# Split weights and both slots of the first product's halves, each at an offset of its own within a 128-byte line

### What is the reference?

```python
# layer 0: relation-weighted messages, summed per target node
x = _layernorm(x + _L0_gnn_ref(x, src, dst, edge_type_8, ...))
# layer 1
ei   = jnp.concatenate([x[src], edge_attr], axis=-1)      # 80000 x (256 + 64)
core = jnp.maximum(ei @ W1 + b1, 0.0) @ W2 + b2
gate = jax.nn.sigmoid(ei @ Wg + bg)
agg  = jax.ops.segment_sum(gate * core, dst, num_segments=2500)
out  = _layernorm(agg + x) * gamma + beta
x    = _layernorm(x + out)
```

### What was edited?

A helper gives each of the eight tiles a room of its own that is 32 words (128 bytes) longer than the tile, and takes the tile a given number of words behind the room's start. `we_hi`, `we_lo`, `w2_hi`, `w2_lo` stand 4, 12, 0 and 28 words in; the two slots of `h_hi` 0 and 24, those of `h_lo` 4 and 20. `h_hi` and `h_lo` become lists of two tiles. `edge_r` keeps its declaration; its place shifts by whole multiples of 128 bytes with the rooms ahead of it. The instructions stay the same but for addresses.

```diff
@@ -20,6 +20,7 @@
 DRAIN0 = 12
 BEAT0 = 12
 WIN = 32
+LINE = 32
 NODE_TILE = 125
 EPS = 1e-5
 SPILLED = (1, 3, 5, 7, 9)
@@ -62,6 +63,11 @@
         def sb(name, shape, dt=F32):
             return ctx.enter_context(nc.sbuf_tensor(name, shape, dt))
 
+        def sb_behind(name, words, before):
+
+            room = sb(name, [P, words + LINE], F32R)
+            return room[:, before:before + words]
+
         def sem(name):
             return ctx.enter_context(nc.semaphore(name))
 
@@ -93,11 +99,11 @@
         wx = sb("wx", [P, C, 2 * D])
         bx_bc = sb("bx_bc", [P, 2 * D])
         we = sb("we", [P, 2 * D])
-        we_hi = sb("we_hi", [P, 2 * D], F32R)
-        we_lo = sb("we_lo", [P, 2 * D], F32R)
+        we_hi = sb_behind("we_hi", 2 * D, 4)
+        we_lo = sb_behind("we_lo", 2 * D, 12)
         w2 = sb("w2", [P, C, D])
-        w2_hi = sb("w2_hi", [P, C, D], F32R)
-        w2_lo = sb("w2_lo", [P, C, D], F32R)
+        w2_hi = sb_behind("w2_hi", C * D, 0).rearrange("p (c d) -> p c d", c=C)
+        w2_lo = sb_behind("w2_lo", C * D, 28).rearrange("p (c d) -> p c d", c=C)
         b2_bc = sb("b2_bc", [P, D])
         gamma_bc = sb("gamma_bc", [P, D])
         beta_bc = sb("beta_bc", [P, D])
@@ -141,8 +147,8 @@
             z0_s = sb0("z0_s", [P, 2, WIDE * D])
         edge_f = sb("edge_f", [DE, 2, GE])
         edge_r = sb("edge_r", [P, 2, GE], F32R)
-        h_hi = sb("h_hi", [P, 2, C, 2 * P], F32R)
-        h_lo = sb("h_lo", [P, 2, C, 2 * P], F32R)
+        h_hi = [sb_behind(f"h_hi{h}", C * 2 * P, at).rearrange("p (c e) -> p c e", c=C) for h, at in ((0, 0), (1, 24))]
+        h_lo = [sb_behind(f"h_lo{h}", C * 2 * P, at).rearrange("p (c e) -> p c e", c=C) for h, at in ((0, 4), (1, 20))]
         msg = sb("msg", [P, QUAD * GROUP, D])
         hot1 = sb("hot1", [P, QUAD, GROUP, WIN])
         sum_rows = sb("sum_rows", [P, D])
@@ -672,7 +678,7 @@
                         act.wait_ge(turned, u + 1)
                         if not (static(u) and u < 2):
                             act.wait_ge(core_ready, u - 1)
-                        act.activation(h_hi[:, ten % 2, :, 0:width_of(u) * P], pre_turned(u, ten),
+                        act.activation(h_hi[ten % 2][:, :, 0:width_of(u) * P], pre_turned(u, ten),
                                        ACT.Relu).then_inc(hi_ready, 1)
                     if windows == 1 and (at := quad_at(k, i, 3)):
                         s, groups = at
@@ -945,8 +951,8 @@
                     for j in range(width_of(u)):
                         to = bank[4 + ten % 2][:, j * D:(j + 1) * D]
                         for c in range(C):
-                            hi = h_hi[:, ten % 2, c, j * P:(j + 1) * P]
-                            lo = h_lo[:, ten % 2, c, j * P:(j + 1) * P]
+                            hi = h_hi[ten % 2][:, c, j * P:(j + 1) * P]
+                            lo = h_lo[ten % 2][:, c, j * P:(j + 1) * P]
                             pe.matmul(to, hi, w2_hi[:, c, :], start=False, stop=False, skip_group_check=True)
                             pe.matmul(to, hi, w2_lo[:, c, :], start=False, stop=False, skip_group_check=True)
                             last = pe.matmul(to, lo, w2_hi[:, c, :], start=False, stop=(c == C - 1),
@@ -1341,8 +1347,8 @@
                         u, ten, it = at
                         dve.wait_ge(hi_ready, u + 1)
                         half, wide = ten % 2, width_of(u) * P
-                        dve.scalar_tensor_tensor(out=h_lo[:, half, :, 0:wide], in0=pre_turned(u, ten), scalar=0.0,
-                                                 in1=h_hi[:, half, :, 0:wide].bitcast(F32), op0=ALU.max,
+                        dve.scalar_tensor_tensor(out=h_lo[half][:, :, 0:wide], in0=pre_turned(u, ten), scalar=0.0,
+                                                 in1=h_hi[half][:, :, 0:wide].bitcast(F32), op0=ALU.max,
                                                  op1=ALU.subtract).then_inc(lo_ready, 1)
                     if at := group_at(k, i, -3, 0):
                         split_lo(at[0], at[1] % 2)
```

### What did one profiled run look like?

One profiled execution on the slowest core, in us unless ns is written; L12 is line 12 of the kernel. 1 busy time (PEld: TensorE's weight loads), 2 busy tenths in 40 slices (PEclk: granted clock), 3 DMA queues, 4 the chain that ended last, 5 costly groups with the idle time before them and its releaser, 6 DMA issues.

```text
span 1772.3 us, 40026 instructions
## 1 busy us (share of the span) xinstructions
PE 1502.3 (85%) x12004; PEld 1384.6 (78%) x12004; DVE 1340.1 (76%) x2828; ACT 763.7 (43%) x1307; POOL 1243.9 (70%) x1257
## 2 busy tenths in 40 slices
PE   4587587767766876777799999999999999999996
PEld 4576476666666766666799999999999999999996
DVE  7567576657675666674678888888889888888886
ACT  3000000000000000000566777777787888888885
POOL 7777777777777777774677776667666676666661
PEclk9789898989988887999899999999999999999998
DMA  6556556556565565564798888888888887888871
GB/s 201 160 170 191 158 175 182 167 170 184 168 178 175 176 185 161 177 186 136 237 283 258 259 268 252 270 253 265 250 266 259 252 263 246 257 248 257 247 233 52
DMA packets 200741, 375.46 MB, mean 212 GB/s; under 512 B 71458, under 2 KB 91503, under 8 KB 200659
## 3 DMA queue, kind: packets, MB, share of 16 engines
q0 software_dynamic: 80000, 245.84, 46.3%
q1 hardware_dynamic: 104232, 112.86, 20.4%
q10 hardware_dynamic: 16426, 15.82, 3.2%
HBM read 324.82 MB, written 49.56 MB: 211 GB/s over the span
## 4 chain that ended last, share of the span: by engine, by line
PE 38%; POOL 30%; issue 16%; DVE 8%; DMA 4%; ACT 3%; DVEq 1%; POOLq 0%; SPq 0%; ACTq 0%
POOL x_rows L494 29%; PE bank L950 6%; PE bank L952 6%; PE bank L918 6%; PE bank L951 6%; PE bank L936 5%; DMA x_rows<-in_x,src_slot 2%; PE bank L889 2%; PE bank L811 2%; DVE msg L1322 2%; PE bank L925 1%; PE bank L924 1%; DVE edge_r L1246 1%; DVE h_lo L1344 1%; ACT L684 1%
## 5 line engine op out<-in xcount | busy, mean ns | idle before, releaser
L509 POOL DMA_INDIRECT rows<-node_table,src_slot x625 | 616.1, 986 | 299.3 <-issue 174.8
L494 POOL DMA_INDIRECT x_rows<-in_x,src_slot x625 | 624.9, 1000 | 192.7 <-issue 188.6
L811 PE MATMUL bank<-whot,x_rows 128*128 128x128 f32 x2500 | 370.6, 314 | 224.2 <-DMA x_rows<-in_x,src_slot 193.0
L811 PEld LDWEIGHTS bank<-whot,x_rows 128*128 128x128 f32 x2500 | 351.9, 226 | 253.3 <-issue 173.8
L950 PE MATMUL bank<-w_hi,h_hi 128*128 128x256 f32 x1250 | 349.0, 279 | 6.9 <-ACT bank L689 6.9
L952 PE MATMUL bank<-w_hi,h_lo 128*128 128x256 f32 x1250 | 347.2, 278 | 0.0
L951 PE MATMUL bank<-w_lo,h_hi 128*128 128x256 f32 x1250 | 346.9, 277 | 0.0
L950 PEld LDWEIGHTS bank<-w_hi,h_hi 128*128 128x128 f32 x1250 | 234.8, 188 | 10.0 <-issue 9.9
L1344 DVE SCALAR_TENSOR_TENSOR h_lo<-bank,h_hi 128x512 fp32r<-128x512 f32 x313 | 214.1, 684 | 33.1 <-ACT h_hi L675 30.9
L1322 DVE TENSOR_TENSOR msg<-rows,bank 128x512 f32<-128x512 f32 x313 | 212.0, 677 | 33.4 <-PE bank L889 30.9
L952 PEld LDWEIGHTS bank<-w_hi,h_lo 128*128 128x128 f32 x1250 | 234.9, 188 | 0.0
(11 more groups left out here) (107 smaller groups left out, 2329.1 us busy)
## 6 DMA issues: line engine op xcount, KB each, us to landing
edge_gates<-z_s SPq DMA_DIRECT2D x150, 256.0 KB
z_s<-edge_gates SPq DMA_DIRECT2D x150, 256.0 KB, 4.4
edge_f<-in_edge_T SPq DMA_DIRECT2D x125, 160.0 KB
x_rows<-in_x,src_slot POOLq DMA_INDIRECT x625
rows<-node_table,src_slot POOLq DMA_INDIRECT x625, 5.0
e_f<-in_edge_spilled_T SPq DMA_DIRECT2D x150, 64.0 KB
node_table<-table_s ACTq DMA_DIRECT2D x20, 250.0 KB
src_slot<-in_src SPq DMA_DIRECT2D x250, 2.5 KB
```

What stands on the lines that cost most here:

```text
L494: pool.indirect_dma_start(out=x_rows[:, q * GROUP + j, :], out_offset=None, in_=x, in_offset=bass.IndirectOffsetOnAxis(ap=src_slot[:, q, j ...
L509: pool.indirect_dma_start(out=rows[:, at, :], out_offset=None, in_=h_table, in_offset=bass.IndirectOffsetOnAxis(ap=src_slot[:, four, j:j + ...
L811: last = pe.matmul(bank[5 + slot][:, c * NB * WIN:(c + 1) * NB * WIN], x_rows[:, q * GROUP + j, c * P:(c + 1) * P], whot[:, slot, j, :, :] ...
```

### What were the times without the change?

| | before |
|---|---|
| median of 3 runs | 1778.73 us |
| profiled execution, its own time | 1774.13 us |
| its span | 1772.3 us |
| TensorE matmul busy | 1502.3 us (85%), 12004 instructions |
| VectorE busy | 1340.1 us (76%) |
| GpSimd busy | 1243.9 us (70%) |
| ScalarE busy | 763.7 us (43%) |
| mean granted TensorE clock | 0.942 of full speed |

### Faster or slower?

The kernel needs nearly the same time, 0.32% more.

The kernel became slower: 1783.95 us against 1777.77 us (medians of nine runs each), a ratio of 1.0032 with a 95% interval of 1.0017 to 1.0047, that is 6.2 us. The profiled execution of after took 1785.29 us, its span is 1783.5 us.

The account below looks back on a forecast made before the run. TensorE was taken to bound the second layer, the first layer being bound by gathers and unchanged. About 2 ns less spacing, 2 x 5.6 = 11 us, takes 1778.7 to about 1767 us, range 1742 to 1786 us.

Parts of the forecast that it names:

- What bounds the kernel: Second layer: TensorE, busy 438.0 and 435.5 of 440 us, sets the pace; its products move the end nearly one for one.
- Two paces of the same products: Second product: twelve equal products stand 0.118 us apart in one chunk, 0.114 us in another, same instructions and clock.
- The sign: Second layer's products: addresses off the same place in a line may remove part of the delay, about 2 ns, 11 us faster.
- The strongest way to the other side: TensorE's products: equal phases were the good case, every product goes to 0.118 us or over, 2 ns more, 1790 us; slower 0.20.
- the forecast's own 5.6 us a ns: Second layer: 18 products a chunk, about 313 chunks, 5,600 products, so one ns of spacing is worth 5.6 us.

### Why was the prediction wrong?

The kernel was forecast at 1767 us, 11 us faster; it came out 6.2 us slower (1783.95 against 1777.77 us, ratio 1.0032, 1.0017 to 1.0047).

**The main cause.** The four split weights no longer stand 2048 bytes (or twice that) apart: each has a room 128 bytes longer than the tile, which puts them 2176 bytes or more apart. TensorE streams them in the second product (`h` against `w2`) and in the gates. With distances of 2176 bytes alone (4224 where the distance was doubled), every tile still at its old place within the 128-byte line and the halves laid out as before, the kernel took 1782.70 us, a ratio of 1.0037 (1.0022 to 1.0052). With the strides of the halves changed alone it took 1778.36 us, 1.0008 (0.9994 to 1.0021), and with only the later tiles shifted 1779.80 us, 0.9999 (0.9987 to 1.0012). The offsets that give the change its name cost or bring nothing in the total time that these runs resolve: with all of them set to 0 in the same rooms the kernel was as slow, 1784.34 us, 1.0039 (1.0028 to 1.0051). Each ratio is against the kernel before as measured beside that run, whose median was 1776.5 to 1780.9 us.

**What bounds the kernel: right.** TensorE was taken to set the pace of the second layer. It is busy 873.5 of 880 us there, and the time followed the pace of its products. The period of a chunk grew by 18.5 ns, which over 313 chunks is 5.8 us.

**Two paces of the same products: right.** In the kernel before, a chunk of the second product (two tiles of 128 edges, 12 products) goes at 113 to 114 or at 117 to 118 ns a product, and the change acts on just that: the mean went from 115.2 to 118.1 ns, and the spacings of at most 115 ns from 58% to 2%.

**The sign: the step that failed.** The prediction said that tiles which no longer fall on the same place in a line may take part of the delay away. The place within the 128-byte line made no difference to the total that the runs resolve; with all places in the line kept the kernel was as slow. What cost was the distance between the weights beyond the line, a side effect of the room's length that the prediction did not look at, and there it was the other way: weights at equal places of a 2048-byte stretch were the good case. The strongest way to the other side that the prediction named, that equal places were the good case and every product goes to the wide 0.118 us, came out in the second product, though by the distance and not by the place in the line.

**The size of that rival.** It was priced at 1790 us, 11 to 12 us more, as if each ns on a product reached the end; at the forecast's own 5.6 us a ns, the measured 2.9 ns on the second product would even be 16 us. It did not all reach the end. Eleven spacings of the second product with 2.9 ns more are 32 ns a chunk, and the gates, in every other chunk, add about 10 on average. Others gave some back: from the last turned row to the first edge product the mean start-to-start time fell from 54.8 to 43.2 ns, and from the gates' last product to the second product from 169.0 to 155.2 ns, in every other chunk, so 7 ns a chunk. The edge products, as long as the others, did not slow down: the spacing from a low to the next high one fell by 5 ns. 32 + 10 - 12 - 7 - 5 = 18 ns, near the 18.5 measured; the terms left out, each under 4 ns, nearly cancel. The first two of those given back are waits that got shorter. From 860 to 1740 us the trace of before has these two, for VectorE's `h_lo` and for ScalarE's seed of the second product (us in total, times, longest us):

```profile
PE bank L950 <- ACT bank L689: 5.5, 17, 0.4
PEld bank L918 <- DVE h_lo L1344: 5.1, 25, 0.3
```

After the change the first is 3.5 us and the second is gone:

```profile
PE bank L956 <- ACT bank L695: 3.5, 17, 0.2
```

That a product which is late uses up a wait behind it fits the other traces: the wait for `h_lo` takes 5.1 to 5.8 us in the three kernels with the weights 2048 bytes apart and at most 2.3 us in the six with moved weights. For the seed it is less clear: that wait is shorter, at 4.2 us, with the halves' strides changed alone too, where the period did not grow.

**What stays open.** Why weights 2048 bytes apart go faster than 2176 apart was not shown: the traces give the starts of the products, not what a read waits for. Nor is it shown that the distance from weight to weight is what counts: rooms for the weights also change how far each of them stands from the halves and the edge features, by up to 384 bytes against the kernel with only the later tiles shifted. Rooms for the halves change distances of that kind too, without cost, but not to the same values. A rule by the distance within 512 bytes from the streamed weights to the tile loaded next does not fit: at one such distance, 192 bytes, from `w2_lo` to the second slot of `h_lo`, the mean spacing is 114.3 ns in the kernel before and 119.1 in the rooms with all offsets 0. Nor were `w2_hi` and `w2_lo` moved without `we_hi` and `we_lo`, or strides other than these tried. Single profiles also show the second layer beginning at 856.0 to 859.9 us in the six kernels with moved weights and at 851.7 to 854.3 us in the three without; the difference of the medians leaves little room for that and no run was made for it.

The Trainium skill's page "SBUF — State Buffer" (Specifications (TRN2)) gives lines of 16 bytes and a penalty for each crossing to a new one. Every offset here is a multiple of 16 bytes and every read is contiguous, so by it nothing would change; for the offsets the runs agree in the total time (1784.34 us with none, 1783.95 us with them), though not for every kind of product (the gates' spacing is 117.7 ns with none, 122.5 with them), and for the strides, 6.2 us by measurement, it has no word.

### What carries over to other kernels?

An edit that changes where a tile starts can also change how far other tiles stand from one another; padding is an edit of its own and wants a run with the padding alone. Where TensorE has no pause left, a few ns of spacing, by address alone, decide a third of a per cent, so compare the spacing of the starts in the trace, not the lengths of the records. Do not take "equal places" for a clash that must be spread: here weights at equal places of a 2048-byte stretch were the better case.

### What did the runs show of the hardware that was not expected?

In the kernel before, the same matmul, 128 rows by 256 columns in fp32r at the full granted clock, starts 113 to 114 ns after its neighbour or 117 to 118 ns. A whole chunk keeps to one of the two: in 59% of the chunks at least four fifths of the spacings are at most 115 ns, in the other 41% at most one fifth, and none lies between. With the weights' strides changed, alone or as in the changed kernel, no chunk is of the first kind. The two paces are not all that occurs then: with the weights' strides changed alone, the mean spacing goes from 114.5 to 121.2 ns by the product's place in the chunk and its slot. Where the weights stand changes how often the narrow pace occurs: 58% of spacings at most 115 ns in the kernel before, 61% with only the later tiles shifted, 48% with the halves' strides changed, and 2% (after) to 25% in the six kernels with moved weights, 19% with their strides changed alone. Each share is from one execution.

The Trainium skill's page "TensorE: Matmul & The Clock Gate" (Wait — 56ns, not 53.3ns?) has back-to-back matmuls at the higher clock start N ÷ 2.4 GHz plus about 2.5 ns apart, for 256 columns an estimate of 109 ns. The traces here lie above it, under another condition: with a weight load ahead of each product, no mean of the second product's spacing in any of the nine kernels is under 115 ns.
